# A rotation moved behind two maxima, and 18 idle transposes ahead of the attention loop

## The edit

VectorE does `rotate(2)` behind `maxima(1, 0)` and `maxima(1, 1)` and not ahead of them. TensorE gets 12 transposes of the identity behind `next_maxima(2)`, ahead of its wait for the last maximum of group 0, and 6 behind `fold_output(2)`, ahead of the first scores. They write bank 7, which `fold_output` writes too, so each set first waits until ScalarE has copied that bank out (`pr.wo_sb`, 2 and 3). Nothing reads what they write.

```diff
+BESIDE_MAXIMA = (12, 6)
...
@@ VectorE @@
                 key_low(dve, 3)
                 maxima_out(0)
-                rotate(2)
                 maxima(1, 0)
                 maxima(1, 1)
+                rotate(2)
                 for n in range(NG):
...
@@ TensorE @@
                 key_transpose(pe, 3)
                 next_maxima(2)
+                pe.wait_ge(pr.wo_sb, 2)
+                keep_warm(BESIDE_MAXIMA[0])
                 maxima_out(0)
 
                 maxima(1, 0)
                 maxima(1, 1)
                 fold_output(pe, 2)
+                pe.wait_ge(pr.wo_sb, 3)
+                keep_warm(BESIDE_MAXIMA[1])
                 for n in range(NG):
```

## The computation

```python
x = x + 0.5 * ffn(layernorm(x))        # silu(g) * u, 704 hidden, then down
x = x + attn(layernorm(x))
x = x + 0.5 * ffn(layernorm(x))
# attn: q = x q_w (16 heads of 128 + 64), 64 latents + 64 rotary key columns per token
scores = jnp.einsum('bqhd,bkhd->bhqk', query, key) / np.sqrt(192)
probs = jax.nn.softmax(scores, axis=-1)
ctx = jnp.einsum('bhqk,bkhd->bqhd', probs, v)
out = jnp.einsum('bsc,oc->bso', ctx, out_w)
```

## Baseline

| what | value |
|---|---|
| time, median of 3 (lowest, highest) | 340.31 us (340.08, 340.34) |
| profiled execution: its time, span of its slowest core (3) | 340.12 us, 338.3 us |
| spans of cores 0 to 7 | 337.0, 336.3, 337.4, 338.3, 337.1, 336.6, 337.3, 337.6 us |
| mean granted clock of cores 0 to 7 | 0.995, 0.995, 0.989, 0.990, 0.991, 0.991, 0.991, 0.985 |
| PE busy, DVE, ACT, POOL | 323.8 (96%), 255.3 (75%), 229.3 (68%), 227.0 us (67%) |
| PE's share of the chain that ended last | 75% |
| L1250, one product of `rotate` on DVE | 693 ns, 28 records |
| L1313, one reduction of `maxima` on DVE | 1221 ns, 58 records |

### Profiler output for the unedited kernel

One profiled execution on the slowest core, in us unless ns is written; L12 is line 12 of the kernel. 1 busy time (PEld: TensorE's weight loads), 2 busy tenths in 40 slices (PEclk: granted clock), 3 DMA queues, 4 the chain that ended last, 5 costly groups with the idle time before them and its releaser, 6 DMA issues.

```text
span 338.3 us, 5692 instructions; the slowest of 8 cores (336.3 to 338.3 us)
## 1 busy us (share of the span) xinstructions
PE 323.8 (96%) x1884; PEld 259.4 (77%) x1884; DVE 255.3 (75%) x422; ACT 229.3 (68%) x422; POOL 227.0 (67%) x207
## 2 busy tenths in 40 slices
PE   8999999998699999999999999999998989989996
PEld 7976989986377777787787787877876767768996
DVE  3487888788958797887887878878989957675632
ACT  2657433515468898878887888888878778846342
POOL 3564844756358998887887787888888578533413
PEclk9999999999789999999999999999999999999999
DMA  6999100000000000000000000000000000000010
GB/s 166 322 337 323 59 0 18 0 3 1 0 0 2 0 2 1 0 2 16 0 3 1 3 0 1 2 0 0 2 1 2 1 0 0 3 0 3 0 33 31
DMA packets 4748, 11.37 MB, mean 34 GB/s; under 512 B 624, under 2 KB 3568, under 8 KB 4080
## 3 DMA queue, kind: packets, MB, share of 16 engines
q1 hardware_dynamic: 4432, 10.88, 10.1%
q10 hardware_dynamic: 288, 0.14, 0.1%
HBM read 10.43 MB, written 0.52 MB: 32 GB/s over the span
## 4 chain that ended last, share of the span: by engine, by line
PE 75%; DVE 7%; POOL 6%; issue 6%; ACT 3%; DMA 1%; DVEq 0%; POOLq 0%; ACTq 0%
PE s_pair L1568 21%; PE pre_bank L1518 8%; PE pair L1585 7%; PE pair L1495 6%; PE pair L577 5%; PE pair L1597 4%; PE pre_bank L577 4%; POOL odd_lows L831 3%; PE bank L1631 3%; PE bank L593 3%; PE pre_bank L666 2%; PE s_pair L666 2%; PE bank L1608 2%; POOL even_lows L831 1%; DVE xn L447 1%
## 5 line engine op out<-in xcount | busy, mean ns | idle before, releaser
L1065 ACT ACTIVATE prob<-s_pair,raise_p 128x512 f32<-128x512 f32 x128 | 87.8, 687 | 34.6 <-PE s_pair L1568 30.6
L831 POOL TENSOR_TENSOR odd_lows<-prob,p_hi 128x512 f16<-128x512 f32 x53 | 72.9, 1390 | 24.7 <-ACT p_hi L1077 21.0
L831 POOL TENSOR_TENSOR even_lows<-prob,p_hi 128x512 f16<-128x512 f32 x53 | 72.9, 1387 | 23.2 <-ACT p_hi L1077 17.3
L1313 DVE TENSOR_REDUCE mx<-pre_bank 128x1 f32<-128x1024 f32 x58 | 70.8, 1221 | 19.0 <-PE pre_bank L1518 18.5
L1077 ACT ACTIVATE p_hi<-prob 128x512 fp32r<-128x512 f32 x120 | 75.4, 629 | 0.0
L1568 PE MATMUL s_pair<-q_hi,kst_lo 128*128 128x512 f32 x128 | 52.4, 409 | 1.0 <-DVE mx L1313 0.9
L1568 PE MATMUL s_pair<-q_hi,kst_hi 128*128 128x512 f32 x128 | 50.7, 396 | 0.0
L1568 PE MATMUL s_pair<-q_lo,kst_hi 128*128 128x512 f32 x128 | 50.5, 394 | 0.0
L1585 PE MATMUL pair<-p_hi,vst 128*128 128x512 f32 x128 | 40.1, 395 | 1.0 <-DVE p_hi L1347 1.0
L1518 PE MATMUL pre_bank<-kst_hi,q_hi 128*128 128x512 f32 x116 | 37.9, 408 | 3.0 <-DVE mx L1313 2.9
L1518 PEld LDWEIGHTS pre_bank<-kst_hi,q_hi 128*128 128x128 f32 x116 | 20.6, 190 | 13.6 <-issue 6.8
(11 more groups left out here) (239 smaller groups left out, 779.4 us busy)
## 6 DMA issues: line engine op xcount, KB each, us to landing
qn_raw<-in_qn SPq DMA_DIRECT2D x2, 1024.0 KB, 15.2
ow_raw<-in_ow SPq DMA_DIRECT2D x1, 2048.0 KB, 20.1
kvu<-in_kvu SPq DMA_DIRECT2D x1, 1024.0 KB, 10.8
qp_raw<-in_qp SPq DMA_DIRECT2D x1, 1024.0 KB, 20.8
dn_raw<-in_dn SPq DMA_DIRECT2D x1, 768.0 KB, 14.7
x<-in_x SPq DMA_DIRECT2D x2, 256.0 KB, 4.1
gu_raw<-in_gu SPq DMA_DIRECT2D x2, 256.0 KB, 5.9
gu_raw<-in_gu SPq DMA_DIRECT2D x1, 512.0 KB, 7.2
```

What stands on the lines that cost most here:

```text
L831: vec.tensor_tensor(p_lo[n % 2][:, kt, :], prob[:, kt % PROB_BUFS, :], f32(p_hi[:, kt % SPLIT_BUFS, :]), ALU.subtract).then_inc(done, 1)
L1065: nc.scalar.activation(prob[:, kt % PROB_BUFS, :], S_BANK[kt % 2], ACT.Exp, bias=raise_p[:, :], scale=SCALE).then_inc(at.e, 1)
L1313: nc.vector.reduce_max(mx[n % 2][:, b:b + 1], maxima_bank(n, b), AX).then_inc(at.mx, 1)
```

## Timing with the edit

The edit hardly moved the run time (-0.4%).

The change takes 338.79 us (median of 5, 338.54 to 339.00) against 340.08 us for the kernel before on the same chip: ratio 0.996, 95% interval 0.9946 to 0.9975, so 1.3 us faster. All times are medians of fast runs; left out are two runs with only the twelve transposes (369.1 and 372.6 us) and one with only the six (356.6 us), in which cores of one die showed a lower clock.

A forecast was written before the change was run, and what follows sets the result against it. TensorE was taken to bound the stretch, its wait followed by half clock. Core 3 gains 1.38 + 0.55 = 1.9 us; with cores 0, 2 and 7 then near level, the maximum falls some 1.5 us to 338.8 us, range 337.5 to 340.5.

The forecast's parts named there:

- what half clock cost the slowest core: Core 3, last-maximum transpose to third score block of group 0: 10.29 us against core 0's 8.91, so 1.38 us that stays.
- the twelve fit: In TensorE's first gap of 1.65 us: twelve transposes take about 1.2 us at full clock and should keep it up.
- the moved rotation: VectorE's rotation of 2.1 us behind the maxima: third score block at 96.3 against 96.86 us, gaining 0.55 us.
- the new chain: Maxima from 89.1, rotation 91.4 to 93.5, add to 94.9, q_hi to 95.6, exponential to 96.3 us, where third score block starts.
- The same queue that the prediction named: ScalarE's queue, which keeps queries_out(2) ahead of the first exponential.
- the forecast 1.9 us for core 3: Sum for core 3: 1.38 us from the clock plus 0.55 us from the later rotation.
- The strongest case for slower: Clock falls anyway, twelve transposes run at half clock, first exponential waits for the later rotation too: 341.2 us; slower: 0.12.

## Afterwards

### Why the prediction was right in time, and which term was wrong

**The main cause is TensorE's clock.** Distances here start at TensorE's transpose of the last maximum of group 0 and end at the third score block of group 0, where nothing else is said. Before, TensorE idled 1.65 us ahead of that transpose, waiting for the maximum. The granted clock fell from 1.00 to 0.50 (2.4 to 1.2 GHz) between 0.7 us ahead of the end of that wait and 1.5 us behind it, and stayed there for 3.4 us on five cores and 6.8 us on three. The five lost next to nothing by the third score block (8.86 to 8.97 us, 8.87 with the clock kept), as they were waiting for VectorE's rotation and maxima meanwhile. Of the three, two lost 0.45 us, and core 3, whose clock fell last, near 89.6 us, and was back last, lost 1.42 us (10.29 us): its half-clock stretch lay on the score blocks. The twelve transposes leave 0.34 us of idle time there, and the clock stays at 1.00 on all eight cores. The time fell from 340.08 to 338.79 us (ratio 0.996, 0.9946 to 0.9975). With the transposes alone, the rotation in its old place, the kernel took 338.83 us; with the rotation moved and the twelve but not the six, 338.75 us; with the rotation moved and the six but not the twelve it took 341.60 us, slower than before. The twelve are what pays.

It is not the chance of one profiled execution. In 13 of 15 other executions of the kernel before, the slowest core had a mean clock of 0.990, as core 3 has here; cores with 0.990 took 338.0 us on average, those with 0.995, as the short stretches leave, 336.6 us. With the transposes alone all cores are at 0.998 or more and take 336.7 us on average. The clock's fall thus costs the cores very differently, and the metric is the slowest.

**Right: what half clock cost the slowest core.** The prediction took 1.38 us, the difference between core 3 (10.29 us) and core 0 (8.91 us), as what the clock cost core 3 and as lasting to the end. With the clock at 1.00 and the rotation in its old place all cores need 8.85 to 8.87 us, so it was 1.42 us, and from that transpose to the end core 3 went from 250.27 to 248.94 us with the transposes alone and 248.85 with the whole change. The loop behind has no slack that takes such a delay back.

**Right: the twelve fit.** The prediction priced twelve transposes at 1.2 us, from the kernel's start. In the gap they end before the maximum does, and only 0.34 us of idle time is left.

**Right as a local sum, wrong as a gain: the moved rotation.** The prediction followed the new chain (two maxima, three rotation products, GpSimd's addition, q_hi, first exponential) and put the third score block 8.35 us behind the transpose, 0.55 us sooner than before even at a good clock. Measured: 8.38 us, 0.5 us sooner. The last link was not the only one: with the first two exponentials put ahead of q_hi the block still came after 8.40 to 8.43 us, as TensorE's maxima of group 2, which need q_hi, stand right ahead of it. The step that failed is the next one, that this gain stays. At the transpose of the maxima of group 2, while TensorE works on group 1, the whole change is at 25.3 us, and so is the kernel with the rotation in its old place and the clock kept. The same queue that the prediction named took it back: ScalarE holds its first exponential until q_hi of group 2 is written, stands idle for 3.2 us and is then behind, so that VectorE waits 1.08 us for it ahead of the shift of group 1 and not 0.62 us. That shift comes 12.93 us behind the first transpose, and 12.96 us with the rotation in its old place. With the two exponentials ahead of q_hi that wait fell to 0.61 us, the transpose of the maxima of group 2 came at 24.83 to 24.86 us, and the kernel took 338.44 us against 338.93 for the change. So of the forecast 1.9 us for core 3 about 1.4 was real.

**Luck in the size.** The forecast of 338.8 us was a gain of 1.5 us from 340.31 us. The measured gain is 1.3 us, from 340.08 us for the kernel before beside it. The gain was 0.2 us too high and the start 0.2 us too high, so the two cancel. Without the moved rotation's 0.55 us the same reckoning, an estimate from the spans before, puts core 3 at 336.9 us and core 7, which lost 0.45 us, near 337.1, so that the maximum falls by some 1.2 us, close to the 1.3 measured.

**Missed: the rotation and the clock are not two separate terms.** The prediction added them. With the rotation moved and no transposes the kernel took 339.34 us (ratio 0.998, 0.9971 to 0.9989), although the clock fell on every core. In its profile the stretch at 0.50 cost nothing by the third score block on three cores, where it lay in the wait for the later q_hi, about 0.5 us on four and 0.9 us on the one with 6.8 us at 0.50; no core lost 1.4 us. A mean clock of 0.990 or lower is also rarer in its core records (22 of 88, before 74 of 120); why is open. With the clock kept the moved rotation is worth nothing that can be measured: both parts together (338.79 and 338.93 us in two comparisons) and the transposes alone (338.83 us) are the same by their intervals.

**The strongest case for slower did not come true.** The prediction priced a fall of the clock in spite of the transposes at 341.2 us. With all 18 transposes, or with the twelve, the clock did not fall. With only the six behind the fall the kernel took 341.60 us, and the scores started 6.27 us behind the transpose on most cores and not 3.93. That is another kernel than the one priced, as it lacks the twelve, and the nearness of the two times shows nothing.

**Not separated.** In the profile before, cores 4 to 7 also had a granted clock of 0.81 between 104 and 110 us, which made the stretch between the transposes of the maxima of groups 1 and 2 13.3 to 13.5 us on them, where cores 0 to 3 took 12.9 us. It is in none of the later profiles, not even in those where the clock fell to 0.50, so no run ties it to the change; core 3, which set the span, did not have it.

### What to carry to other kernels

Look at the granted clock in short stretches behind each wait of a TensorE-bound kernel: here a wait of 1.65 us was followed by half clock, which cost 1.4 us on the core that recovered last, and the metric is that core. Fill the wait with idle work only as far as it fits (12 transposes took 1.47 us of 1.65 us), and ahead of the fall: six transposes behind it ran at half clock on seven of eight cores and held the scores back. When an operation is moved for a local lead, follow every in-order queue that it passes one group further; here ScalarE's queue cost the half microsecond again until two ready exponentials were put ahead of the waiting operation.

### What the runs showed of the hardware

- Twelve transposes of a 128x128 f32 identity in the wait of 1.65 us hold the granted clock at 1.00: with them in place it never fell between 84 and 114 us on any of eight cores, in four kernels, and without them it fell on every core, in three. The Trainium skill, "TensorE: Matmul & The Clock Gate", Part 4: PE-mode transpose, says that the full clock does not engage for TensorE's transpose mode, as it doesn't count as busy in the same way. For these transposes the measurement differs and decides: without the twelve (the rotation moved, the six in place) the kernel took 341.60 us, with them 338.79 us.
- Behind the same wait of 1.65 us, with the same work ahead of it, the clock fell at different moments and for different lengths: in one execution from 88.0 to 91.5 us on core 0 (its transpose at 87.95) and from 89.6 to 96.4 us on core 3 (88.03). This is where 1.4 of the 2.0 us between the fastest and the slowest core came from; the rest is when a core came to this point.
- Besides 1.00 and 0.50 the profile before shows 0.81 on four cores of one die for about 6 us. The Trainium skill, "TensorE: Matmul & The Clock Gate", Part 1, section "Seeing it yourself", describes a peak-current limiter that takes a whole die to 13/16 of the clock, 81.2%. The value (0.81) and the four cores of one die agree with it; no run here shows the cause.
